# Expert weights of a decoder layer loaded from SyncE's queue instead of ScalarE's

**Profile.** One profiled execution on the slowest core, in us unless ns is written; L12 is line 12 of the kernel. 1 busy time (PEld: TensorE's weight loads), 2 busy tenths in 40 slices (PEclk: granted clock), 3 DMA queues, 4 the chain that ended last, 5 costly groups with the idle time before them and its releaser, 6 DMA issues. The chain is left out here.

```text
span 616.8 us, 17220 instructions
## 1 busy us (share of the span) xinstructions
PE 578.8 (94%) x6780; PEld 414.5 (67%) x6780; DVE 445.3 (72%) x1504; ACT 405.0 (66%) x520; POOL 314.0 (51%) x199
## 2 busy tenths in 40 slices
PE   6798888999999999999999999999999988899994
PEld 2544644777677877777677767786677756585664
DVE  2467476758897888888887889788878886267456
ACT  1425754796659765886579666976588657866661
POOL 5165432646357444665357544834566536155553
PEclk9898997999999999999999999999999999899999
DMA  6540111010200030002100120003000110000000
GB/s 179 157 138 27 46 49 43 5 30 1 72 14 10 2 91 28 22 2 62 56 21 3 46 73 19 4 2 108 10 22 3 35 55 4 2 19 2 2 18 18
DMA packets 31607, 23.08 MB, mean 37 GB/s; under 512 B 2808, under 2 KB 30216, under 8 KB 31528
## 3 DMA queue, kind: packets, MB, share of 16 engines
q1 hardware_dynamic: 23801, 16.59, 9.2%
q10 hardware_dynamic: 7375, 4.97, 2.7%
q0 software_dynamic: 352, 0.43, 0.4%
HBM read 13.90 MB, written 5.46 MB: 31 GB/s over the span
## 5 line engine op out<-in xcount | busy, mean ns | idle before, releaser
L540 POOL TENSOR_TENSOR gl<-g,gh 128x1024 f16<-128x1024 f32 x96 | 204.1, 2135 | 176.3 <-ACT gh L705 104.3
L716 ACT ACTIVATE g<-ps,b 128x512 f32<-128x512 f32 x256 | 168.5, 686 | 91.8 <-PE ps L1003 90.4
L1372 DVE SCALAR_TENSOR_TENSOR acc<-ps,cw,acc 128x128 f32<-128x128 f32 x448 | 125.9, 344 | 67.6 <-PE ps L1024 50.9
L1022 PE MATMUL ps<-w2h,gh 128*128 128x128 f16 x768 | 133.6, 219 | 1.9 <-DVE acc L1372 1.5
L1024 PE MATMUL ps<-w2h,gl 128*128 128x128 f16 x768 | 133.4, 219 | 0.0
L1023 PE MATMUL ps<-w2l,gh 128*128 128x128 f16 x768 | 133.4, 219 | 0.0
L1001 PE MATMUL ps<-x2h,w1h 128*128 128x512 f16 x256 | 98.6, 385 | 4.8 <-ACT g L716 4.8
L1003 PE MATMUL ps<-x2h,w1l 128*128 128x512 f16 x256 | 98.0, 383 | 0.0
L1002 PE MATMUL ps<-x2l,w1h 128*128 128x512 f16 x256 | 98.0, 383 | 0.0
L1022 PEld LDWEIGHTS ps<-w2h,gh 128*128 128x128 f16 x768 | 75.1, 98 | 18.1 <-issue 10.8
L1023 PEld LDWEIGHTS ps<-w2l,gh 128*128 128x128 f16 x768 | 75.1, 98 | 5.4 <-issue 1.6
(11 more groups left out here) (189 smaller groups left out, 900.2 us busy)
## 6 DMA issues: line engine op xcount, KB each, us to landing
q_rep<-q_parts SPq DMA_DIRECT2D x24, 128.0 KB
x<-in_x SPq DMA_DIRECT2D x8, 256.0 KB, 3.6
w_stage<-in_L_ffn_w ACTq DMA_DIRECT2D x1, 2048.0 KB, 10.9
q_swap<-q SPq DMA_DIRECT2D x16, 128.0 KB, 2.1
q_parts<-qx SPq DMA_DIRECT2D x16, 128.0 KB, 2.1
k_rep<-k_parts SPq DMA_DIRECT2D x24, 77.0 KB
out<-fin SPq DMA_DIRECT2D x7, 256.0 KB, 2.5
g<-in_L_ffn_w ACTq DMA_DIRECT2D x6, 256.0 KB, 3.1
```

Of the source, the lines that this page charges most:

```text
L540: pool.tensor_tensor(gl[:, j % SPLIT_RING, :, :], g32[:, e % RING, :, :], gh[:, j % SPLIT_RING, :, :], ALU.subtract).then_inc(s["lo"], 1)
L716: act.activation(g32[:, e % RING, h, :], bH[:, h, :], ACT.Gelu, bias=b1[:, e, h:h + 1], scale=1.0 / WS).then_inc(s["gelu"], 1)
L1022: pe.matmul(o, ghb, w2h[:, j, h, :], start=(h == 0), stop=False)
L1372: m = dve.scalar_tensor_tensor(out=(acc_all if e == E - 1 else acc)[:, b, :], in0=second_bank(f, e)[:, b * P:(b + 1) * P], scalar=cw[:, b, ...
```

**Timings so far.**

| what | value |
|---|---|
| three executions | 616.39, 617.83 (median), 619.74 us |
| span of the profiled execution | 616.8 us |
| TensorE busy | 578.8 us (94%) |
| VectorE busy | 445.3 us (72%) |
| ScalarE busy | 405.0 us (66%) |
| GpSimd busy | 314.0 us (51%) |
| SyncE's DMA queue | 16.59 MB, 9.2% of 16 engines |
| ScalarE's DMA queue | 4.97 MB, 2.7% of 16 engines |
| w1 load, issue to landing | 10.9 us |
| k_parts store, issue to landing | 2.7 us |
| gelu of group 0's q starts | 17.12 us |
| group 0's first scores start | 50.56 us |

**Computes.**

```python
q = gelu(x @ Wq.T + bq) + 0.21;  k = gelu(x @ Wk.T + bk) + 0.21;  v = x @ Wv.T + bv
z = 1 / (einsum(q, mean(k)) + 1e-6)                     # 16 heads of 8 channels
kv = einsum(rope(k) * scale, v * scale)
x = ln(x + ln_gamma_beta(einsum(rope(q), kv) * z + x))
Q, K, V = x @ Wq + bq, ctx @ Wk + bk, ctx @ Wv + bv
x = ln(x + (softmax(Q @ K.T / sqrt(8)) @ V) @ Wo + bo)
probs = softmax(x @ router_w + router_b)                # the best 4 of 16, renormalised: c
for e in range(16):                                     # w1: 16 x 128 x 256, w2: 16 x 256 x 128
    acc += (gelu(x @ w1[e] + b1[e]) @ w2[e] + b2[e]) * c[:, e]
x = ln(x + acc)
```

**Modification.** The load of w1 and the eight loads of w2 leave ScalarE's program. SyncE issues all nine, one after another, right behind `swap(0)` and ahead of `zero(0)`, `stage_k(0)` and everything that follows in its program. The sizes, tiles, semaphores and all other places stay.

```diff
-LOAD_W = (8, 29, 45, 57)
-W1_W = (6,)
...
+            def load_w1():
+
+                sp.dma_start(w_stage[:, :].rearrange("p (e n) -> p e n", e=E),
+                             A["L0_ffn_w1"].rearrange("e c n -> c e n")).then_inc(s["ld_w1"], 16)
+
+            def load_w2():
+
+                for n in range(4):
+                    for h in range(HALF):
+                        rows = slice(h * P, (h + 1) * P)
+                        to, load = (w2, "ld_w2") if n == 0 else (w2_stage[n - 1], "ld_w2s")
+                        sp.dma_start(to[:, :, h, :], A["L0_ffn_w2"][n::4, rows, :].rearrange("e i n -> i e n")).then_inc(s[load], 16)
...
             swap(0)
+            load_w1()
+            load_w2()
             sp.wait_ge(s["i_rows"], 6)
             zero(0)
             stage_k(0)
...
-                if p == W1_W[0]:
-                    act.dma_start(w_stage[:, :].rearrange("p (e n) -> p e n", e=E),
-                                  A["L0_ffn_w1"].rearrange("e c n -> c e n")).then_inc(s["ld_w1"], 16)
...
-                for n, place in enumerate(LOAD_W):
-                    if p == place:
-                        for h in range(HALF):
-                            rows = slice(h * P, (h + 1) * P)
-                            to, load = (w2, "ld_w2") if n == 0 else (w2_stage[n - 1], "ld_w2s")
-                            act.dma_start(to[:, :, h, :], A["L0_ffn_w2"][n::4, rows, :].rearrange("e i n -> i e n")).then_inc(s[load], 16)
```

**Outcome.** The edit saved 0.91% of the run time.

The changed kernel takes 611.24 us (median of 13 executions, 609.27 to 613.30) against 617.83 us before (13 executions on the same chip, 613.81 to 622.59). The ratio is 0.9909, with a 95% interval of 0.9885 to 0.9932: faster by 0.9%, or 6.6 us. The profiled execution of after took 612.78 us with a span of 610.7 us; the span before was 616.8 us. One execution of the kernel before, among those timed beside the experiments, took 732.41 us at a granted clock of 0.748 and is left out of their medians.

What follows compares the result with a forecast made beforehand. Until group 0's scores a chain of short steps and waits was taken to bound the kernel; 3.55 us gained at the head, eaten by SyncE's queue, left scores 0.6 us earlier to 0.9 later: 618.3 us, range 615.4 to 621.6.

Steps and rivals of the forecast that it cites:

- The head's gain: Start-up, TensorE's wait for the gelu of q: moving the loads gives back 3.55 us and no more.
- the queue eats the gain: SyncE's queue delays k_parts and group 1's x; scores start between 0.6 us earlier and 0.9 us later than before.
- The price of a later w2 issue: On SyncE, after the first half of w2: 1.36 us for each of the other seven issues.
- the first pair: First w2 loads on SyncE, expected to block as on ScalarE, where the first two issues took 5.90 us.
- The store's landing: Store of k_parts, behind the weights in SyncE's queue: issued at about 34, landing at about 37.5 to 39 us.
- x's landing: Group 1's x on SyncE: issued at 39.5 to 41, landing 3.4 us later, at 43 to 44.5 us.
- A shift moves the end one for one: Until group 0's scores a chain of short steps and waits binds, so a shift there moves the end equally.

**Why the prediction was wrong.**

I forecast 618.3 us and no change to speak of; it is 611.24, outside the range.

**The main cause of the gain** is where the weight loads stand: they now start behind group 0's gelu of q and behind the exchange of q's rows. In the kernel before, two w2 issues ahead of the gelu held ScalarE for 5.90 us; now the gelu starts at 11.66 us in place of 17.12. The queue is not what gained: with all loads left on ScalarE's queue, but placed behind both, the kernel took 610.84 us. Leaving only the gelu's way free is not enough: with the first w2 issues moved and w1 still ahead of the exchange, it took 616.47 us. There the exchange of q's rows, earlier like the rest of the head, fell into w1's transfer, and one of its transfers took 5.6 us in place of 2.1.

**The head's gain: right in kind, too small.** I said that TensorE's wait for the gelu would go and give back 3.55 us and no more. The first kv matmul came 3.87 us earlier. What "no more" left out is the clock: behind the idle wait it had been granted at 0.5 from about 18 to 21.5 us, and without it at 1.0, which made the second kv pair 5.56 us earlier. Two runs on the changed kernel tell the two terms apart in their traces. With the wait put back as work on TensorE the clock held and the second kv pair came 2.00 us behind the first matmul; with a wait of the same length put back as idling the clock fell and it took 3.63 us. In the totals, 614.26 us and 616.76 us, the difference is less certain, as the single executions of the two overlap.

**The step that failed: the queue eats the gain.** I forecast that SyncE's nine issues would hold it until about 32.5, that the store of k_parts would be issued at about 34 and land at 37.5 to 39, and that x would land at 43 to 44.5, where TensorE would want it at 40.1. Measured: the issues ended at 29.78, the store was issued at 31.20 and the spread that waits for it began at 34.52, TensorE came to x at 38.13 and had it at 39.83. The price of a later w2 issue was right (8.24 us for six, 1.37 each, against 1.36). Too high were the start (17.21 in place of 18.2, as the clock had held) and the first pair (3.65 us, against the 5.90 that I had carried over from ScalarE's queue). The store's landing was somewhat too late as well. Weights were indeed still under way when it was issued: the DMA engines' busy share was 0.90 to 1.00 from 31.0 to 32.5 us, and the median store of k_parts over the eight groups lands in 2.0 us. But its 3.32 us were no more than before, as there two w2 loads issued on ScalarE's queue at 31.96 had met the same store; I had forecast 3.5 to 5. So the weights cost TensorE a wait of 1.70 us for x, where I had forecast 2.9 to 4.4, and they took it from a larger gain: 5.5 us at the head became 3.78 at x and at the scores, where I had forecast about nothing. That the issues would block, and delay x, was right; x's landing was mis-sized by 3 to 5 us.

**A shift moves the end one for one: only roughly so.** With 3.28 us of busy wait put back at the head of the changed kernel the median rose by 3.0 us. But with x loaded ahead of the store the scores started 1.87 us earlier and the median stayed (611.32 us), and with the wait of the kernel before filled with work the scores were 0.2 us earlier and the median 3.5 us lower. The medians minus the start of the scores, which is read from one trace each, range from 563.7 to 567.3 us over the eight kernels of this study. The traces show falls of the clock at other places behind the head in each. In the profiles of before and after, the stretch from the first scores to the second pass lost 1.8 us of the gain (clock at 0.5 for about twice as long), and the one from the first expert to group 1's maxima added 3.2: 0.4 by a shorter wait for q_rep (2.08 against 2.50 us), the rest with the clock, 0.5 before and 1.0 after at 97.5 to 102.5.

So of 6.1 us between the spans 3.78 are the head's, shown step by step in the trace, and 2.3 came behind the scores, most of it with the clock. Over all executions the mean granted clock was 0.987 after and 0.982 before, which agrees in sign. What decides where a later fall comes stays open, and so how much of the 2.3 us the change itself brought. A fall in the head does not settle it: the kernel with all loads behind the exchange on ScalarE's queue held its clock in the head and still fell to 0.5 at 90 to 98.

**What to carry to other kernels.**

Ask of every bulk load not only which engine issues it but what stands behind it, twice: the issuing engine's own next instruction, which a blocked issue can hold for microseconds (5.90 us here), and any small transfer on the critical chain, which a load on another queue can delay as well (5.6 us in place of 2.1). Put weights that are needed late behind the last small transfer of the chain's head. Where an engine's wait goes away, look at the granted clock behind it before pricing the gain. Price a store behind bulk loads from when its issuing engine is free and from what is still under way then, and look whether the store had met such loads before the change too.

**What the runs showed of the hardware.**

The same two issues of w2 right behind w1 held ScalarE for 5.90 us in one execution and 7.78 us in another, and SyncE for 3.45 to 3.65 us in four kernels; issued 5.5 and 8.3 us behind w1, they took ScalarE 0.94 and 0.96 us. Each further w2 issue of 256 KB behind a held pair took SyncE 1.37 us in the changed kernel (8.24 us for six).

A store of 154 KB issued 1.4 us behind the last of 4 MB of loads on the same queue was followed by its spread after 3.32 us; with two 256 KB loads under way on the other queue in its place, the interval was the same, and the median store landed in 2.0 us.

TensorE's idling of 3.39, 3.43 and 3.55 us was followed by a clock of 0.5 in three kernels. From the first kv matmul to the second pair it took 3.69 and 3.63 us at that clock, and 2.00 to 2.01 us in three kernels at 1.0. Matmuls on an idle tile in the wait of the kernel before, which compute nothing, left the clock at 1.0 there; that kernel's median was 3.5 us lower (by its interval 0.3 to 4.2).
